# A vision transformer's first image: its preparation spread over all engines, first head's rows written without the DRAM copy

## The chip, the cores and the metric

The kernel runs on one core of a Trainium2 chip. The metric is the device time of one execution in microseconds. Five engines work side by side, each in the order of its own queue, and wait for each other on semaphores: TensorE (PE; its weight loads are PEld), VectorE (DVE), ScalarE (ACT), GpSimd (POOL) and SyncE (SP), which here issues every DMA.

## The reference

Eight images of 3 x 224 x 224 are cut into 3136 patches of 4 x 4, embedded into 128 features, and two class rows are put in front (N = 3138 tokens). One transformer block follows: attention on 8 heads of 16 features, and a network of 16 experts of which one is chosen per image.

```python
h = patches @ W.T + b                        # and two class rows in front
x = layernorm(h)
q, k, v = split(x @ Wqkv.T + bqkv)           # 8 heads of 16
q, k = rope(q), rope(k)                      # each even/odd pair of features turned by its token's angle
attn = softmax(q @ k.T * HEAD_DIM ** -0.5)   # per image and head, 3138 x 3138
h = h + concat(attn @ v) @ Wproj.T + bproj
y = layernorm(h)
scores = softmax(mean(y, tokens) @ Wg + bg); idx = argmax(scores)
out = h + scores[idx] * (y @ We[idx] + be[idx])
```

## The kernel before

Attention is one long pipeline over 8 images x 8 heads. A head's score matrix, laid out as 2 x 25 strips of 1570 queries by 128 keys, is cut into 78 units of 1008 columns. For each unit `qk` (line 1116) computes scores into one of three PSUM buffers S, ScalarE's `exp_unit` (line 653) takes the exponential into a ring E, and `pv` (line 1139) multiplies it with the values. A score's operands QA and KA hold each head's 16 features three times (high and low parts), with two rows of shifts, and all that twice: on partitions 0 to 49 and 64 to 113, so that the two halves of a unit use different row groups of TensorE.

While image b goes through attention, the pieces of image b+1's preparation (`A_PIECES`: embed, rows, value, query, key) and of image b-1's end (`C_PIECES`) are placed between its score groups. Only the first image has nothing to hide behind: its preparation runs ahead of the first score, in this order.

1. SyncE loads pixels and weights (line 379). ScalarE waits for the eight early ones (w_qk the last), squares rows of the weights, and a bound on the scores is worked out that decides (`flag`, `needed`) whether maxima have to be searched; with these inputs they haven't. SyncE, VectorE and TensorE read the flag before they go on.
2. `before_piece` embeds 25 tiles of 128 tokens in seven groups (line 1030), one PO buffer each in turn; VectorE copies a group out to H (line 735) and takes its statistics (line 693). `aggregate` (lines 700 to 713) makes inverse deviations, a column per tile.
3. TensorE turns them into 25 rows of 128, VectorE copies these to RT (line 744), SyncE stores them to DRAM (`store_rows`) and reads them back, spread over 51 partitions (`load_rows`). VectorE multiplies the pixels by them (`scale_job`, line 794). The weights WV and WQK have been folded with the embedding meanwhile.
4. Values: 25 tiles (line 1033), with the bias added by VectorE (line 757).
5. Fourteen chunks of 448 tokens, seven of queries and seven of keys: two half matmuls (line 1040), and on VectorE seven passes: bias (771), swap of neighbouring features (778), product with COS (779) and SIN (780), sum (781), the upper bits (784), the rest (786), into PARTS. The keys use PARTS again, so the first key chunk waits until the queries' stores to `qk_scratch` are done.
6. SyncE stores PARTS by spans of two chunks (`store_parts`, line 421), and reads from DRAM the first head's rows into QA (line 450) and KA (line 458), and the rows of shifts (line 460, zeros here). The first score waits for all of them.

```python
store_parts(0, 0)
sp.wait_ge(qk_stored, 128)
sp.wait_ge(v_stored, 64)
sp.wait_ge(rows_set, 4)
load_queries(0, 0, 0)
store_parts(0, 1)
with sp.If(needed > 0):
    find_maxima(0)
sp.wait_ge(qk_stored, 256)
sp.wait_ge(shift_zeroed, 16)
load_keys(0, 0, 0)
```

SyncE then enters a loop over images and heads, in which it loads the next head's operands (lines 446 to 460) and stores what the current one gives. GpSimd only sets constants at the start and later copies each head's values into VX (line 628).

## Time and profile before

| what | us |
|---|---|
| median of three runs | 4791.28 (4790.34 to 4793.45) |
| profiled execution | 4789.7 |
| its span, first to last instruction | 4787.8 |
| first score matmul | 145.09 |
| exponentials, share of the span | 95% (4543.1 busy on ScalarE) |

The page gives busy time by engine, the chain of work that ended last, and the costliest groups; queries give the same for a stretch, a line or a tile. An engine's busy share is a mean over all stages; the stage touched here is the first 3% of the span.

### The profile page before, as it was taken

The page shows a single profiled execution, that of the slowest core. Times are in us where ns is not written, and L with a number is a line of the kernel's source. Part 1 is how long each engine was busy: PE and PEld are TensorE (multiplying, and loading weights), DVE is VectorE, ACT ScalarE, POOL GpSimd, SP SyncE. Part 2 cuts the span into 40 slices and gives each one's busy share as a digit, 9 for nine tenths or more (in the row PEclk, how much of TensorE's full clock was granted, in tenths as well). Part 3 has the DMA queues.
Part 4 walks back from the last instruction along what each step waited for, and adds up shares of the span by engine and source line. Part 5 has one row for each costly group of instructions (what it writes and reads, how often), then busy time and mean ns, then how long its engine had stood idle before and what let it go on. Part 6 is the DMA issues. An engine that isn't in the chain of part 4 may idle for free.

```text
span 4787.8 us, 109219 instructions
## 1 busy us (share of the span) xinstructions
PE 4544.3 (95%) x44762; PEld 2279.8 (48%) x44762; DVE 1204.9 (25%) x2773; ACT 4543.1 (95%) x5018; POOL 58.7 (1%) x76
## 2 busy tenths in 40 slices
PE   4799999999999999999999999999999999999994
PEld 3444444554445545454444544455444554444442
DVE  6203101243013420135011440124301243001304
ACT  0799999999999999999999999999999999999992
POOL 0000000000000000000000000000000000000000
PEclk9999999999999999999999999999999999999996
DMA  4324323533334432442334432353333442243122
GB/s 143 69 64 95 63 36 71 106 86 55 65 63 109 90 51 50 92 109 61 66 58 104 95 63 49 71 106 85 56 65 62 110 90 46 50 71 73 31 37 66
DMA packets 133878, 351.07 MB, mean 73 GB/s; under 512 B 22157, under 2 KB 94496, under 8 KB 119584
## 3 DMA queue, kind: packets, MB, share of 16 engines
q1 hardware_dynamic: 133328, 343.66, 35.3%
q8 instruction: 354, 5.80, 0.6%
q14 instruction: 196, 1.61, 0.1%
HBM read 224.79 MB, written 118.78 MB: 72 GB/s over the span
## 4 chain that ended last, share of the span: by engine, by line
ACT 44%; PE 43%; issue 9%; DVE 2%; DMA 1%; SPq 0%; DVEq 0%
ACT E L653 44%; PE PO L1139 21%; PE S L1116 18%; PE PO L1063 2%; PE PO L1040 1%; PE PO L1033 1%; PE PO L1030 1%; DMA XNT<-rows_scratch 0%; DMA QA<-shift_scratch 0%; DVE QB L771 0%; DVE QSH L778 0%; DVE PARTS L786 0%; DVE QSH L780 0%; DVE QB L781 0%; DVE QB L779 0%
## 5 line engine op out<-in xcount | busy, mean ns | idle before, releaser
L653 ACT ACTIVATE E<-S 128x1008 f32<-128x1008 f32 x4992 | 4536.6, 1063 | 141.1 <-PE S L1116 136.0
L1139 PE MATMUL PO<-E,VX 128*32 128x393 f32 (+4 forms) x27136 | 2462.4, 480 | 0.0
L1116 PE MATMUL S<-QA,KA 50*128 50x504 f32 (+30 forms) x13120 | 2116.5, 396 | 105.8 <-ACT E L653 42.6
L1116 PEld LDWEIGHTS S<-QA,KA 50*128 50x128 f32 x13120 | 1215.6, 182 | 1334.6 <-ACT E L653 1182.2
L1139 PEld LDWEIGHTS PO<-E,VX 128*32 128x32 f32 x27136 | 825.2, 109 | 928.7 <-issue 439.7
L906 DVE COPY OB<-PO 128x393 f32<-128x393 f32 x128 | 72.7, 568 | 1082.0 <-PE PO L1139 1077.5
L1040 PE MATMUL PO<-XNT,WQK 51*128 51x224 f32 x448 | 133.3, 387 | 30.8 <-DVE QB L771 30.5
L757 DVE TENSOR_TENSOR VRES<-PO,BV 128x512 f32<-128x512 f32 (+1 forms) x56 | 35.4, 634 | 471.7 <-PE PO L1033 471.7
L735 DVE COPY H<-PO 128x512 f32<-128x512 f32 (+1 forms) x56 | 35.5, 634 | 460.2 <-PE PO L1030 459.7
L899 DVE SCALAR_TENSOR_TENSOR VRES<-PO,gcol,VRES 128x512 f32<-128x512 f32 (+1 forms) x56 | 38.6, 693 | 447.0 <-PE PO L1063 446.7
L771 DVE TENSOR_SCALAR QB<-PO,BQK 128x448 f32<-128x448 f32 (+1 forms) x112 | 76.6, 684 | 266.6 <-PE PO L1040 262.6
L876 DVE TENSOR_TENSOR VRES<-PO,H 128x512 f32<-128x512 f32 (+1 forms) x56 | 35.4, 632 | 412.6 <-PE PO L1063 412.5
L1063 PE MATMUL PO<-WP,XN 128*32 128x128 f32 x1584 | 83.0, 291 | 34.5 <-DVE XN L864 33.7
L803 DVE STREAM_TRANSPOSE XNT<-XN 32x800 f32<-32x800 f32 x112 | 112.3, 1003 | 2.5
L1040 PEld LDWEIGHTS PO<-XNT,WQK 51*128 51x128 f32 x448 | 84.8, 204 | 45.2 <-DVE QB L771 37.2
L628 POOL COPY VX<-VH 128x400 f32<-128x400 f32 x64 | 49.5, 773 | 4498.4 <-DMA VH<-v_scratch 3165.5
L1033 PE MATMUL PO<-WV,XNT 51*128 51x128 f32 (+1 forms) x400 | 79.1, 291 | 14.3 <-DVE XNT L794 14.3
L1063 PE MATMUL PO<-WS,XNT 128*32 128x128 f32 x1584 | 82.4, 289 | 1.4 <-DVE VRES L899 1.4
L1033 PEld LDWEIGHTS PO<-WV,XNT 51*128 51x128 f32 (+1 forms) x400 | 72.6, 202 | 20.8 <-issue 14.6
L1030 PE MATMUL PO<-WE,DX 51*128 51x128 f32 (+1 forms) x400 | 79.2, 292 | 0.0
L1030 PEld LDWEIGHTS PO<-WE,DX 51*128 51x128 f32 (+1 forms) x400 | 72.7, 202 | 7.0 <-DVE H L735 0.8
L778 DVE STREAM_SHUFFLE QSH<-QB 128x448 f32<-128x448 f32 (+1 forms) x112 | 74.5, 666 | 0.9
(97 smaller groups left out, 862.0 us busy)
## 6 DMA issues: line engine op xcount, KB each, us to landing
QA<-qk_scratch SPq DMA_DIRECT2D x384, 196.1 KB
KA<-qk_scratch SPq DMA_DIRECT2D x384, 196.1 KB
qk_scratch<-PARTS SPq DMA_DIRECT2D x96, 448.0 KB, 3.0
o_scratch<-OB SPq DMA_DIRECT2D x128, 196.5 KB, 2.0
v_scratch<-VRES SPq DMA_DIRECT2D x32, 400.0 KB, 2.4
VH<-v_scratch SPq DMA_DIRECT2D x64, 200.0 KB, 2.8
DX<-r_scratch SPq DMA_DIRECT2D x48, 196.5 KB
XN<-o_scratch SPq DMA_DIRECT2D x48, 196.5 KB
```

What stands on the lines that cost most here:

```text
L628: nc.gpsimd.tensor_copy(VX[par][:, :, 0:HD], VH[par][:]).then_inc(v_staged, 1)
L653: nc.scalar.activation(E[:, at:at + UW].rearrange("p (n w) -> p n w", w=BW), S[u % SLOTS][:, :, 0:BW], ACT.Exp, scale=SCALE).then_inc(prob ...
L771: nc.vector.tensor_scalar(QB[:, 0:w], bank[:, 0:w], BQK[:, side:side + 1], None, ALU.add).then_inc(a_drained, 1)
L778: nc.vector.stream_shuffle(QSH[:, 0:w], QB[:, 0:w], swap)
L803: last = nc.vector.transpose(XNT[32 * j:32 * j + 32, :].rearrange("p (t c) -> p t c", c=P)[:, :, 32 * i:32 * i + 32], XN[32 * i:32 * i + 3 ...
L906: nc.vector.tensor_copy(OB[:], PO[half][:, 0:JW]).then_inc(o_out[half], 1)
L1030: last = nc.tensor.matmul(bank[0:r, at:at + C], XS[:, t * P:t * P + r], WE[:], start=True, stop=True)
L1033: last = nc.tensor.matmul(bank[0:r, at:at + C], XR[:, t * P:t * P + r], WV[0:FK, :], start=True, stop=True)
L1040: last = nc.tensor.matmul(bank[:, x:y], WQK[0:FK, side, :], XR[:, s + x:s + y], start=True, stop=True)
L1063: last = nc.tensor.matmul(bank[y:y + m, at:at + C], src[:, t * P + y:t * P + y + m], w[:], start=True, stop=True)
L1116: last = nc.tensor.matmul(S[u % SLOTS][0:r, n, at:at + w], KA[par][rows_, kt * P:kt * P + r].bitcast(F32R), QA[par][rows_, q0:q0 + w].bitc ...
L1139: last = nc.tensor.matmul(PO[half][32 * j:32 * j + 32, to:to + c1 - c0], VX[par][0:r, kt, :], E[0:r, c0 % EW:c0 % EW + c1 - c0], start=kt ...
```

## The change

For the first image only:

- w_embed and ident come right behind the pixels, with a semaphore of their own; the flag is read after the preparation.
- WE and the pixels are copied to partitions 64 to 114 as well, and the groups of the embedding alternate between the two row groups and four PSUM banks. ScalarE copies H out and the folded weights; VectorE keeps the statistics.
- The 25 rows of inverse deviations are spread over 51 partitions by TensorE (a column of the identity, broadcast, as weights) into PSUM, and VectorE multiplies the pixels by that. Nothing goes through DRAM.
- A second matmul per chunk gives the swapped features directly (weights with neighbouring columns swapped). ScalarE adds its bias, GpSimd multiplies it by SIN; VectorE adds bias and multiplies by COS in one pass, sums, and splits.
- The last three chunks (of keys) are copied out of PSUM by ScalarE, so that scores may use S.
- SyncE writes the first head's rows from PARTS into QA and KA directly, span by span, and stores the spans for the other heads beside that. The first score waits for the queries, the first four chunks of keys and the shifts; later units wait for the other keys.

The diff, cut to what the text speaks of:

```diff
+        XS2, XR2 = DX[TILE:TILE + FK, :], XNT[TILE:TILE + FK, :]
...
+        RT = QB[TILE:TILE + NT, 0:P]
+        RT_ROWS = QB[TILE:TILE + FK, 0:P]
...
+        WX = [WS[TILE:TILE + FK, :], gb[TILE:TILE + FK, :]]
+        EMBED_PS = [PO[0][:, :], PO[1][:, :], S[2][:, 0, :], S[2][:, 1, :]]
+        WECT_PS, FOLD_PS, ROWS_PS, BOUND_PS = S[0][:, 0, 0:FK], S[1][0:FK, 0, 0:3 * C], S[0][0:NT, 1, 0:P], S[1][0:1, 1, :]
+        SPREAD_PS = [S[0][0:FK, 0, :], S[2][0:FK, 1, :]]
...
+        LATE = 2 * NC - 3
+
+        def late_near(i):
+            return NUM[:, CMAX * (i - LATE):CMAX * (i - LATE) + CHUNKS[i % NC][1]]
+
+        def turned_side(i):
+            if i >= LATE:
+                return NUM[:, CMAX * (i - LATE + 3):CMAX * (i - LATE + 3) + CHUNKS[i % NC][1]]
+            return E[:, CMAX * (i % 3):CMAX * (i % 3) + CHUNKS[i % NC][1]]
...
+        def near_side(i):
+            if i >= LATE:
+                return (QB, QSH)[i % 2][:, 0:CHUNKS[i % NC][1]]
+            return E[:, CMAX * (3 + i % 3):CMAX * (3 + i % 3) + CHUNKS[i % NC][1]]
...
-            for dst, src, arrived in ((WE[:], io["w_embed"], early_in), (WROW, io["w_row"], early_in),
-                             (BQK[:], io["b_qk"], early_in), (HSUM[:], io["head_sum"], early_in),
-                             (ident[:], io["ident"], early_in), (WV[:], io["w_v"], early_in),
+            for dst, src, arrived in ((WE[0:FK, :], io["w_embed"], embed_in), (ident[:], io["ident"], embed_in),
+                             (WROW, io["w_row"], early_in),
+                             (BQK[:, 0:2], io["b_qk"], early_in), (BQK[0:C:2, 2:4], io["b_qk"][1:C:2, :], early_in),
+                             (BQK[1:C:2, 2:4], io["b_qk"][0:C:2, :], early_in), (HSUM[:], io["head_sum"], early_in),
+                             (WV[:], io["w_v"], early_in),
                              (BV[:], io["b_v"].partition_broadcast(P), early_in), (WQK[:], io["w_qk"], early_in),
...
-            sp.wait_ge(bound_step, 10)
-            needed = sp.value_load(flag[0:1, 0:1], min_val=0, max_val=1)
...
-            store_rows(0)
-            load_rows(0)
+            sp.sem_inc(rows_stored, 16)
+            sp.sem_inc(rows_in, 16)
+            sp.wait_ge(h_copied, NG)
             store_h(0)
             sp.wait_ge(xs_ready, NG)
             load_pixels(1)
+            def store_span(side, n):
+                x, y = CHUNKS[QSPAN[n][0]][0], CHUNKS[QSPAN[n][1] - 1][0] + CHUNKS[QSPAN[n][1] - 1][1]
+                for p in range(PARTS_):
+                    sp.dma_start(qk_s[0, side, p, :, x:y], PARTS[:, p, x:y]).then_inc(qk_stored, 16)
+
+            def first_rows(side, n, arrived):
+
+                wait_apart(sp, parts_ready, NC * side + QSPAN[n][1], passed)
+                x, y = CHUNKS[QSPAN[n][0]][0], CHUNKS[QSPAN[n][1] - 1][0] + CHUNKS[QSPAN[n][1] - 1][1]
+                for base in (0, TILE):
+                    for i, at in enumerate(ROWS_AT):
+                        sp.dma_start((QA, KA)[side][0][base + at:base + at + HD, x:y],
+                                     PARTS[0:HD, (Q_PARTS, K_PARTS)[side][i], x:y]).then_inc(arrived, 16)
+
+            def late_keys():
+                for n in (2, 3):
+                    first_rows(1, n, keys_late[n - 2])
+                for n in (2, 3):
+                    store_span(1, n)
+
+            sp.sem_inc(qk_in[0], 16 * LOADS)
             store_v(0)
-            store_parts(0, 0)
-            sp.wait_ge(qk_stored, 128)
-            sp.wait_ge(v_stored, 64)
             sp.wait_ge(rows_set, 4)
-            load_queries(0, 0, 0)
-            store_parts(0, 1)
+            for n in range(4):
+                first_rows(0, n, first_in)
+                store_span(0, n)
+                if n == 1:
+                    sp.wait_ge(v_stored, 64)
+                    sp.dma_start(VH[0][:], v_s[0, :, 0, :, :]).then_inc(v_in[0], 16)
+            sp.wait_ge(bound_step, 10)
+            needed = sp.value_load(flag[0:1, 0:1], min_val=0, max_val=1)
+            for n in range(2):
+                first_rows(1, n, first_in)
             with sp.If(needed > 0):
+                for n in range(2):
+                    store_span(1, n)
+                late_keys()
                 find_maxima(0)
+            sp.wait_ge(shift_zeroed, 16)
+            for base in (0, TILE):
+                sp.dma_start(QA[0][base + SHIFT_AT:base + SHIFT_AT + SHIFT_ROWS, 0:N],
+                             shift_s[0, :, 0:N]).then_inc(first_in, 16)
+            with sp.If(needed < 1):
+                for n in range(2):
+                    store_span(1, n)
+                late_keys()
             sp.wait_ge(qk_stored, 256)
-            sp.wait_ge(shift_zeroed, 16)
-            load_keys(0, 0, 0)
...
+            pool.wait_ge(weights_in, 6 * 16)
+            for i in range(2 * NC):
+                x, w = CHUNKS[i % NC]
+                pool.wait_ge(side_ready, i + 1)
+                nc.gpsimd.tensor_tensor(turned_side(i), turned_side(i), SIN[:, x:x + w], ALU.mult).then_inc(side_turned, 1)
...
+            for g, (t, n) in enumerate(GROUPS):
+                r = LAST if g == NG - 1 else P
+                act.wait_ge(a_issued, g + 1)
+                nc.scalar.activation(H[0:r, 4 * g:4 * g + n, :],
+                                     EMBED_PS[g % 4][0:r, 0:n * C].rearrange("p (t c) -> p t c", c=C),
+                                     ACT.Copy).then_inc(h_copied, 1)
+            act.wait_ge(folded, 6)
+            pairs = [ps.rearrange("p (c two) -> p two c", two=2) for ps in (FOLD_PS[:, C:2 * C], FOLD_PS[:, 2 * C:3 * C])]
+            nc.scalar.activation(WV[0:FK, :], FOLD_PS[:, 0:C], ACT.Copy)
+            nc.scalar.activation(WQK[0:FK, :, :], FOLD_PS[:, C:3 * C].rearrange("p (s c) -> p s c", c=C), ACT.Copy)
+            for side in range(2):
+                wx = WX[side].rearrange("p (c two) -> p two c", two=2)
+                for i in range(2):
+                    last = nc.scalar.activation(wx[:, i, :], pairs[side][:, 1 - i, :], ACT.Copy)
+            last.then_inc(folded, 1)
...
+            for g in range(NG):
+                x, y = 4 * g * P, min(N, 4 * g * P + 4 * P)
+                act.wait_ge(xs_ready, g + 1)
+                nc.scalar.activation(XR2[:, x:y], XR[:, x:y], ACT.Copy).then_inc(xs_copied, 1)
+            for i in range(2 * NC):
+                side = i // NC
+                act.wait_ge(a_issued, 2 * NG + 1 + i + 1)
+                if i >= LATE:
+                    nc.scalar.activation(late_near(i), S[i % 3][:, 0, 0:CHUNKS[i % NC][1]], ACT.Copy)
+                elif i >= 3:
+                    act.wait_ge(parts_ready, i - 2)
+                nc.scalar.activation(turned_side(i), S[i % 3][:, 1, 0:CHUNKS[i % NC][1]], ACT.Identity,
+                                     bias=BQK[:, 2 + side:3 + side]).then_inc(side_ready, 1)
...
+            dve.wait_ge(embed_in, 32)
+            nc.vector.tensor_copy(WE[TILE:TILE + FK, :], WE[0:FK, :])
+            dve.wait_ge(pixels_in, 32)
+            for half in range(2):
+                x, y = NP_ // 2 * half, (NP_ // 2, N)[half]
+                nc.vector.tensor_copy(XS2[:, x:y], XS[:, x:y]).then_inc(doubled, 1)
...
+            def first_statistics(g):
+                dve.wait_ge(h_copied, g + 1)
+                statistics(H, g, GROUPS[g][1]).then_inc(a_drained, 1)
...
+            aggregate(ac, 0)
+            dve.sem_inc(rstd_ready, 1)
+            dve.wait_ge(a_issued, NG + 1)
+            nc.vector.tensor_copy(RT, ROWS_PS).then_inc(a_drained, 1)
...
+            def first_scale(g):
+                x, w = 4 * g * P, min(N - 4 * g * P, 4 * P)
+                dve.wait_ge(spread, g + 1)
+                nc.vector.tensor_tensor(XR[:, x:x + w], XS[:, x:x + w], SPREAD_PS[g % 2][:, 0:w], ALU.mult
+                                        ).then_inc(xs_ready, 1)
...
+            dve.wait_ge(weights_in, 6 * 16)
+            for i in range(2 * NC + 1):
+                if i < 2 * NC:
+                    side, (x, w) = i // NC, CHUNKS[i % NC]
+                    dve.wait_ge(a_issued, 2 * NG + 1 + i + 1)
+                    if i >= 3:
+                        dve.wait_ge(parts_ready, i - 2 if i < LATE + 2 else i - 1)
+                    if i >= LATE:
+                        dve.wait_ge(side_ready, i + 1)
+                    nc.vector.scalar_tensor_tensor(near_side(i), late_near(i) if i >= LATE else S[i % 3][:, 0, 0:w], BQK[:, side:side + 1],
+                                                   COS[:, x:x + w], ALU.add, ALU.mult).then_inc(a_drained, 1)
+                if i > 0:
+                    j = i - 1
+                    side, (x, w) = j // NC, CHUNKS[j % NC]
+                    near = near_side(j)
+                    hi, lo = PARTS[:, 0, x:x + w], PARTS[:, 1, x:x + w]
+                    if side == 1 and x == 0:
+                        dve.wait_ge(qk_stored, 128)
+                        dve.wait_ge(first_in, 16 * 6 * 4)
+                    dve.wait_ge(a_drained, 2 * NG + 1 + j + 1)
+                    dve.wait_ge(side_turned, j + 1)
+                    ac.link(nc.vector.tensor_tensor(near, near, turned_side(j), ALU.add), 0)
+                    ac.link(nc.vector.tensor_scalar(hi.bitcast(U32), near.bitcast(U32), TOP12, None, ALU.bitwise_and), 0)
+                    nc.vector.tensor_tensor(lo, near, hi, ALU.subtract).then_inc(parts_ready, 1)
...
+            def g_first(b, h):
+                return isinstance(b, int) and b == 0 and h == 0
+
             def qk(b, h, u, wait=True):
                 par = h % 2
-                if u == 0:
+                if g_first(b, h):
+
+                    if u == 0:
+                        pe.wait_ge(first_in, 16 * (6 * 4 + 6 * 2 + 2))
+                    last_key = min(P * ((strips_begun(UW * (u + 1)) - 1) % NT) + P, N) - 1
+                    late = next(n for n, (c0, c1) in enumerate(QSPAN) if last_key < CHUNKS[c1 - 1][0] + CHUNKS[c1 - 1][1]) - 1
+                    if late > 0 and strips_begun(UW * (u + 1)) <= NT:
+                        pe.wait_ge(keys_late[late - 1], 16 * 6)
+                elif u == 0:
                     pe.wait_ge(qk_in[par], 16 * LOADS * (HEADS // 2 * b + h // 2 + 1))
...
+            pe.wait_ge(pixels_in, 32)
+            pe.wait_ge(embed_in, 32)
+
+            def first_embedding(g, part):
+
+                t, x, w = 4 * g + part, (XS, XS2)[g % 2], (WE[0:FK, :], WE[TILE:TILE + FK, :])[g % 2]
+                last = nc.tensor.matmul(EMBED_PS[g % 4][0:rows_of(t), part * C:part * C + C], x[:, t * P:t * P + rows_of(t)],
+                                        w, start=True, stop=True)
+                if part == GROUPS[g][1] - 1:
+                    last.then_inc(a_issued, 1)
+
+            for g in range(0, NG, 2):
+                pe.wait_ge(doubled, 1 if 4 * (g + 2) * P <= NP_ // 2 else 2)
+                if g >= 4:
+                    pe.wait_ge(h_copied, g - 2)
+                for part in range(4):
+                    for i in range(g, min(g + 2, NG)):
+                        if part < GROUPS[i][1]:
+                            first_embedding(i, part)
+                if g == 0:
+                    pe.wait_ge(folded, 3)
+                    nc.tensor.transpose(WECT_PS, WEC, ident[0:FK, 0:FK]).then_inc(folded, 1)
...
+            def spread_row(t):
+
+                g = t // 4
+                last = nc.tensor.matmul(SPREAD_PS[g % 2][:, (t % 4) * P:(t % 4) * P + P],
+                                        ident[TILE:TILE + FK, TILE + t:TILE + t + 1].to_broadcast([FK, FK]), RT_ROWS,
+                                        start=True, stop=True)
+                if t in (4 * g + 3, NT - 1):
+                    last.then_inc(spread, 1)
+
+            for t in range(8):
+                spread_row(t)
...
+            pe.wait_ge(folded, 7)
+            for g in range(NG):
+                if g >= 2:
+                    pe.wait_ge(a_drained, NG + 1 + g - 1)
+                for part in range(GROUPS[g][1]):
+                    before_piece(0, NG + 1 + g, PO[g % 2], part)
+                    if 4 * g + 8 + part < NT:
+                        spread_row(4 * g + 8 + part)
+            pe.wait_ge(xs_copied, NG)
+            pe.wait_ge(bound_step, 8)
+            for i in range(2 * NC):
+                side, (x, w) = i // NC, CHUNKS[i % NC]
+                if i >= 3:
+                    pe.wait_ge(a_drained, 2 * NG + 1 + min(i - 2, LATE))
+                    pe.wait_ge(side_ready, i - 2)
+                nc.tensor.matmul(S[i % 3][:, 0, 0:w], WQK[0:FK, side, :], XR[:, x:x + w], start=True, stop=True)
+                nc.tensor.matmul(S[i % 3][:, 1, 0:w], WX[side], XR2[:, x:x + w], start=True, stop=True).then_inc(a_issued, 1)
             pe.wait_ge(bound_step, 10)
             needed = pe.value_load(flag[0:1, 0:1], min_val=0, max_val=1)
...
-            pe.wait_ge(a_drained, NA)
+            pe.wait_ge(side_ready, 2 * NC)
```

## Rows read from the trace of the kernel before

**Rows 1.** The page's head: the span and the number of instructions.

```profile
span 4787.8 us, 109219 instructions
```

**Rows 2.** Busy time by stretch: length; PE, PEld, DVE, ACT, POOL; PEclk, DMA share, GB/s.

```profile
0.00:145.09 145.09, 50.09 (x168) 39.14 (x168) 83.21 (x216) 5.15 (x10) 9.95 (x13) 1.00 0.47 138
145.09:4642.00 4496.91, 4418.55 (x43675) 2197.86 (x43675) 1069.02 (x2420) 4486.01 (x4950) 48.77 (x63) 1.00 0.36 72
```

**Rows 3.** Chain that ended last, first 220 us: start us, length us, what.

```profile
5.99 4.93 DMA WQK<-in_w_qk
...
37.88 1.33 DMA rows_scratch<-QB
39.29 11.55 DMA XNT<-rows_scratch
...
51.80 10.86 PE PO L1033 x48
...
96.09 3.00 DMA qk_scratch<-PARTS
...
130.00 2.24 DMA qk_scratch<-PARTS
...
135.16 9.79 DMA QA<-shift_scratch
145.09 0.80 PE S L1116 x2
```

**Rows 4.** Timeline of the opening: start us, length us, engine, line, operation.

```profile
7.02 2.71 POOL L619 MEMSET KA<- 128x3138 f32 x1
...
26.27 0.69 DVE L735 COPY H<-PO 128x512 f32<-128x512 f32 x1
27.00 0.87 DVE L693 BATCH_NORM_STATS2 STATS<-H 128x6 f32<-128x128 f32 x4
27.98 0.69 DVE L735 COPY H<-PO 128x512 f32<-128x512 f32 x1
...
31.83 1.75 DVE L700 BATCH_NORM_AGGREGATE MV<-STATS 128x2 f32<-128x6 f32 x25
```

**Rows 5.** Timeline, one chunk of queries on VectorE and the next one's start.

```profile
69.73 0.68 DVE L771 TENSOR_SCALAR QB<-PO,BQK 128x448 f32<-128x448 f32 x1
...
72.30 0.62 DVE L781 TENSOR_TENSOR QB<-QB,QSH 128x448 f32<-128x448 f32 x1
72.96 0.39 DVE L784 TENSOR_SCALAR PARTS<-QB 128x448 uint32<-128x448 uint32 x1
73.38 0.63 DVE L786 TENSOR_TENSOR PARTS<-QB,PARTS 128x448 f32<-128x448 f32 x1
74.05 0.68 DVE L771 TENSOR_SCALAR QB<-PO,BQK 128x448 f32<-128x448 f32 x1
```

**Rows 6.** Timeline: GpSimd's copies of values and SyncE's transfers of rows.

```profile
101.97 0.73 POOL L628 COPY VX<-VH 128x400 f32<-128x400 f32 x1 [92.21 <-DMA VH<-v_scratch]
102.36 0.59 DVE L784 TENSOR_SCALAR PARTS<-QB 128x448 uint32<-128x448 uint32 x1
...
132.25 1.26 SPq L458 DMA_DIRECT2D KA<-qk_scratch  x3
...
167.04 0.25 SPq L460 DMA_DIRECT2D QA<-shift_scratch  x1
...
225.06 0.52 POOL L628 COPY VX<-VH 128x400 f32<-128x400 f32 x1 [78.99 <-PE PO L1139]
295.42 0.52 POOL L628 COPY VX<-VH 128x400 f32<-128x400 f32 x1 [69.83 <-PE PO L1139]
```

**Rows 7.** Line 1116 from 145 to 149 us: ns min/median/max, starts, forms.

```profile
L1116 PE MATMUL S<-QA,KA x15: 246/642/786, 145.1 to 148.8; 50*128 50x504 f32 x9, 50*128 50x58 f32 x1, 50*128 50x446 f32 x1, 50*128 50x116 f32 x1
```

**Rows 8.** ScalarE's groups by shape: busy us, mean ns; idle before, releasers.

```profile
L653 ACT ACTIVATE E<-S 128x1008 f32<-128x1008 f32 x4992 | 4536.6, 1063 | 141.1 <-PE S L1116 136.0 <-issue 0.3
L634 ACT ACTIVATE XN<-XN 128x128 f32<-128x128 f32 x1 | 0.3, 309 | 8.9 <-DMA WQK<-in_w_qk 8.9
```

More of the change, by code:

```diff
@@ L308, in vit_tower @@
         xs_ready = sem("xs_ready")
+        first_in = sem("first_in")
+        keys_late = [sem(f"keys_late{i}") for i in range(2)]
+        doubled = sem("doubled")
+        h_copied = sem("h_copied")
+        spread = sem("spread")
+        xs_copied = sem("xs_copied")
+        side_ready = sem("side_ready")
+        side_turned = sem("side_turned")
         parts_ready = sem("parts_ready")
@@ L1029, in before_piece @@
                         if kind == "embed":
-                            last = nc.tensor.matmul(bank[0:r, at:at + C], XS[:, t * P:t * P + r], WE[:],
+                            last = nc.tensor.matmul(bank[0:r, at:at + C], XS[:, t * P:t * P + r], WE[0:FK, :],
                                                     start=True, stop=True)
@@ new lines, in _ @@
+            for g in range(0, NG, 2):
[9 more added lines that the diff above has]
+                    nc.tensor.transpose(WECT_PS, WEC, ident[0:FK, 0:FK]).then_inc(folded, 1)
+                if g == 4:
+                    pe.wait_ge(folded, 5)
+                    pe.wait_ge(early_in, 8 * 16)
+                    nc.tensor.matmul(FOLD_PS[:, 0:C], WECT, WV[:], start=True, stop=True)
+                    nc.tensor.matmul(FOLD_PS[:, C:3 * C], WECT, WQK[:, :, :].rearrange("p s c -> p (s c)"),
+                                     start=True, stop=True).then_inc(folded, 1)
```

93 lines of the change are left out of this document (44 added, 49 removed).

## The prediction

> **What bounds the kernel now.** I read the page's head first [rows 1], then the busy time by stretch [rows 2], then the chain of work that ended last [rows 3], then the timeline of the opening. From 145.09 us on ScalarE is busy for 4486.0 of 4496.9 us with exponentials: that stretch is bound by them, and the diff leaves its 4992 exponentials, its matmuls and its tail as they are. Before 145.09 ScalarE works for 5.2 us and VectorE for 83.2 of 145.1: there the first image is prepared, and nothing overlaps it. So a change to the opening moves everything behind it by as much as it moves the first score matmul. The question is one number: when does the first score start, instead of at 145.09? The chain [rows 3] shows what it waits for now: weights until 10.92, the embedding and its statistics until 37.88, the row of inverse deviations through DRAM and back until 50.84 (1.33 + 11.55 us), values from 51.80 to 62.66, fourteen chunks of queries and keys on VectorE with a pause in the middle for the stores of the queries (96.09 to 99.09), then key rows back from DRAM until 144.95.
>
> **Embedding.** The change sends w_embed and ident right behind the pixels and lets TensorE start on those. The trace has no wait on the pixels alone. Bounds: they were issued by 2.9 us and precede w_qk, which landed at 10.92 [rows 3], so they land before that; I take 8.5. VectorE then doubles WE and the pixels onto partitions 64 to 114 before the first matmul. A one-input pass of VectorE in SBUF takes 0.39 us for 448 columns [rows 5], a tensor copy of 1568 about 1.0 (an estimate from that row, with some 0.15 of it taken as fixed). GpSimd's memset of KA runs until 9.73 [rows 4]; I let the copies wait for it, so half the pixels are doubled at 10.7 (9.7 if not).
>
> A group of four tiles takes TensorE 1.71 us (copies start at 26.27 and 27.98 [rows 4]), 0.427 a tile. Groups now go in pairs on row groups 0 and 64. That such pairs run side by side is shown for the scores: the first two, of 504 columns on those same two row groups, end together after 0.80 us [rows 3], where the median one of that stretch takes 0.64 [rows 7]. They are another data type, so I take side by side, with one after the other as the far bound (+5 us). Pairs: 10.7 to 12.4, a transpose, to 14.7, to 16.4, the folded weights (384 columns at that rate and two waits, 1.6) to 18.0, the last tile to 18.5. ScalarE copies groups out at about 0.64 us each (between 0.31 for 128 columns and 1.06 for 1008 [rows 8]). VectorE has only statistics left, 0.87 a group [rows 4], and ends them about 19.4. From there to the row of deviations in SBUF the before took 31.83 to 37.88, 6.0 us [rows 3, 4], and nothing in it changes but the bank: 25.3 instead of 37.8, **12.5 us** gained.
>
> **Scaling.** The DRAM round trip (37.88 to 50.84, 13.0 us) goes; 25 little matmuls spread the row over partitions. At 0.427 each, four give 1.7 us, the product 0.69: first scaled columns at about 28.0. TensorE does eight of them and the bound's two matmuls before the first value: 29.0. ScalarE's norms for the bound come after its copies, beside VectorE's statistics and aggregate, and have until 28 for it. The values took 10.86 us [rows 3], bound by TensorE; the other 17 spreading matmuls stand between them on the other row group: nothing if side by side, 17 x 0.427 = 7.3 if not. I take nothing: values end at 39.7, where the before had them end at 62.66. VectorE has two passes of 0.7 a group there, under TensorE's 1.71, and hides.
>
> **Chunks.** A chunk cost VectorE 4.32 us (69.73 to 74.05 [rows 5]). Left are four of its seven passes: bias and cosine (as line 771, 0.68 and a gap of 0.05), and to the next start each sum 0.66, mask 0.42, difference 0.67: 2.48. ScalarE takes the swapped half from a second matmul (the same columns of weights, swapped) with its bias, about 0.6, and GpSimd multiplies it by the sines. TensorE's two matmuls of a chunk, 448 columns each at 0.427 for 128, are 1.5 us and a tail side by side, 3.0 and a tail in sequence. GpSimd's multiplication of 448 elements does not occur before. Its copy of 400 takes 0.52 alone [rows 6]; with two inputs I bound it between 0.58 (as a copy) and 1.16 (twice that), and take 1.0, as two inputs are nearer two copies. So VectorE sets the pace, unless it and GpSimd hold each other up. At 101.97 the rows show that they can: the copy took 0.73 instead of 0.52, and VectorE's mask beside it 0.59 instead of 0.39 [rows 5, 6]. Bounds for the period: 2.48 (no hold-up), 3.5 (all of GpSimd's 1.0 added). I take 2.85: GpSimd hides under the pass that reads PSUM (0.73), and the rest, with a little loss, is added.
>
> The Trainium skill speaks against this part: "SBUF — State Buffer", section "Who interferes with whom", says that a VectorE instruction with two SBUF inputs, or in a two-port mode, and a GpSimd instruction that reads SBUF exclude each other for the whole instruction. The lengthened pair at 101.97 agrees with it. By the "GPSIMD Engine Reference", section 3.1, a two-input operation is 1.96 times VectorE's, an estimate of 1.2 us here, and the period would be about 3.0.
>
> The first chunk: matmuls to 41.6, ScalarE to 42.3, GpSimd to 43.3, VectorE's three last passes to 45.4. Query chunk 7 ends at 45.4 + 6 x 2.85 = 62.5. Then VectorE stands, as now, until the queries have left PARTS. What SyncE issues for a span: six row transfers and two stores at 0.42 each [rows 6], 3.4 us. Span 3 waits for chunk 6 (59.7), span 4 is issued from 63.2 to 66.6, and a store lands in 2.2 to 3.0 [rows 3]: 69.1, a pause of some 6 us. The transfers of rows are new on this queue: behind them stand only the span's stores, and VectorE is who waits. Four key chunks follow, the first with its inputs ready: 4 x 1.75 + 3 x 0.73 + 1.3 for GpSimd = 10.5, to 79.6. This is the point where the first scores used to wait for three chunks more.
>
> **Last rows.** SyncE issues six row transfers (2.65), passes a branch (not on the path now; I take 0.5), issues two shift rows (0.6), and they land about 1.8 later (1.33 for the row of 12.5 KB and more [rows 3]): **85.2**. Bounds: 1.3, and the 9.79 us that the shift rows took behind 1.2 MB of key rows in the before; these are a third of the bytes from SBUF, so I stay near the lower. TensorE and VectorE read the flag later now; TensorE's copy of that is hidden behind the 6 us in which it waits for rows. The three late chunks end about 87, their rows land by 95. The scores first need them after 14 strips of 1570 columns, 22 exponentials at 0.91 us (70.36 us per head [rows 6] over 78), at 105. That cover is 10 us; each microsecond beyond it would cost one. SyncE enters its loop at about 95, 10 us after the first score, where now it stands ready before it. It then loads head 1, which took until 167.3 [rows 6], 22 us behind the first score, and is needed 70 us behind it. ScalarE, VectorE and GpSimd have nothing of image 2 waiting in that time.
>
> **Sum.** 145.1 - 85.2 = 59.9 us less. The profiled execution took 4789.7 (span 4787.8 and 1.9 around it): 4729.8; the median of the runs is 1.6 above it, so **4731**.
>
> **Rivals.** (a) The row groups don't run side by side in this data type. Then embedding +5.0, values +7.3, the first chunk +1.5 and each chunk at 3.0 or a little more, +2: the first score at 101, **4747**. For: no such pair of it in the trace. Against: the score pair. (b) GpSimd's whole multiplication holds VectorE, as it would where it gets in between two of VectorE's passes that need both: a period of 3.5, six times 0.65 before the pause and four times 0.7 after it: 7 us later, **4738**. For: 101.97. Against: GpSimd runs up to two chunks ahead, and its turn falls on the pass that reads PSUM. The rule quoted above allows both courses: it leaves open which of the two engines starts first. (c) The rows that the change sends "straight" are no faster than those from DRAM, being 16 partitions each, six at a time and behind the stores: 9.8 us for the last rows and as much for the pause: 12 later, **4743**. (d) Slower: SyncE is one queue in order, and head 1's operands stand behind the late keys and their stores. Head 1 can start 70.4 us after the first score. From SyncE's entry to its loop at 95 and 22 us of loading there is a slack of 39. Only if the late keys' waits held it for 39 + 59.9 + 9.6 = 109 us would the time be more than 0.2% up, **4801** and beyond; half of that only eats the gain. Nothing in the trace lasts that long: VectorE's chunks are 2.5 to 3.5 each. (e) The opening is hidden anyway, or the change undoes itself: about **4791**. The idle ScalarE in [rows 2] speaks against it.
>
> **How the numbers follow.** Forecast 0.58, (a) 0.10, (b) 0.18, (c) 0.10, (d) 0.02, (e) 0.02. Lower end: no hold-up (-3), copies not held by the memset and pixels a little sooner (-2), matmuls quicker than 0.427 a tile where they are packed more densely than now, which the trace cannot show (-4 at most, VectorE's passes being next): 4722, and 4720 with the lower bound on landing. Upper end takes in (a), (b), (c): 4750. 0.2% is 9.6 us, about what a measurement of this kernel can tell from no change; all but (d) and (e) are beyond it: faster 0.96, same 0.02, slower 0.02.
>
> **What would show it.** In the changed kernel's chain: statistics done near 19.4, deviations near 25.3, first value near 29, first chunk's difference near 45, a pause of about 6 us at 63 to 69, the first score near 85. The matmuls of a pair overlapping within 0.1 us decides (a); the start-to-start time of a chunk on VectorE and the length of GpSimd's passes decide (b); the gap between the last difference needed and the first score decides (c); an idle ScalarE at 20, 30 or 70 us behind the first score would be the late keys or head 1. I am wrong in kind if the exponentials' own stretch (4496.9 us) changes by more than 2 us.

## The result and the profile after

The changed kernel takes **4753.84 us** (median of six runs, 4751.65 to 4755.07) against 4791.28 before: ratio 0.9921, 95% interval 0.9908 to 0.9934. That is 37.4 us less, where 60 were forecast, and above the forecast's upper end of 4750. The profiled execution took 4752.44 us with a span of 4750.7 (before: 4787.8 [rows 1]). Busy time by stretch, with the columns of [rows 2], cut at the first score as there:

```profile
0.00:107.49 107.49, 58.49 (x216) 34.35 (x217) 61.59 (x155) 23.74 (x47) 27.52 (x27) 0.62 0.50 149
107.49:4604.50 4497.01, 4418.67 (x43674) 2197.73 (x43675) 1068.61 (x2420) 4485.52 (x4950) 50.00 (x63) 1.00 0.36 72
```

The first score starts at 107.49 instead of 145.09, which is 37.6 us sooner. The second line is the second line of [rows 2] again: as long, with ScalarE busy for 4485.5 us instead of 4486.0. So the whole gain, and the whole of what is missing, lies ahead of the first score. The chain that ended last, of the opening (start us, length us, what), answers to [rows 3]:

```profile
10.77 2.08 PE PO L1321 x16
...
23.98 0.42 PE S L1185
...
24.85 3.62 PE S L1350 x16
...
28.65 0.72 PE PO L1193 x2
29.37 0.59 PE S L1350 x2
29.97 0.72 PE PO L1193 x2
...
50.39 0.59 PE S L1350 x2
50.98 3.49 PE PO L1193 x15
...
79.92 0.59 SPq L573
...
86.97 2.23 DMA qk_scratch<-PARTS
89.22 0.64 DVE E L1099
...
99.59 0.83 DVE PARTS L1101
...
104.79 2.57 DMA QA<-shift_scratch
...
107.49 0.80 PE S L1287 x2
```

The DRAM round trip is gone from it, and the shift rows take 2.57 us instead of 9.79. In the round trip's place stands a stretch of 22 us (28.65 to 50.98) in which two value matmuls (line 1193) and two spreading matmuls (line 1350) take turns; the last values follow alone, to 54.47. Set beside the marks of the prediction:

| mark (us) | forecast | measured | step longer by |
|---|---|---|---|
| deviations in SBUF | 25.3 | 24.70 (a copy of 0.28 from 24.42) | -0.6 |
| last value | 39.7 | 54.47 | **+15.4** |
| first chunk's difference | 45.4 | 61.55 (60.07 + 1.48) | +1.4 |
| query chunk 7 | 62.5 | 79.40 (78.77 + 0.63) | +0.75 |
| end of VectorE's pause | 69.1 | 89.22 | +3.2 |
| key chunk 4 | 79.6 | 100.42 | +0.7 |
| first score | 85.2 | 107.49 | +1.5 |

The last column is each step's length less its forecast length; it adds up to 22.3 us, the distance of the forecast from the result.

### The profile page after: what moved, and what is told of

Read it like the earlier page. It is cut to its first block, busy times and chain, and to the rows that moved or that the text cites. A ratio compares the mean times of both kernels' runs of the same rounds, so it can differ in the third digit from the quotient of the medians.

```text
span 4750.7 us, 109396 instructions
## 1 busy us (share of the span) xinstructions
PE 4552.9 (96%) x44812; PEld 2274.9 (48%) x44812; DVE 1182.9 (25%) x2712; ACT 4561.3 (96%) x5055; POOL 77.5 (2%) x90
## 4 chain that ended last, share of the span: by engine, by line
PE 45%; ACT 44%; issue 9%; DVE 2%; DMA 1%; SPq 1%; DVEq 0%; ACTq 0%
ACT E L759 44%; PE PO L1310 22%; PE S L1287 18%; PE PO L1223 2%; PE PO L1200 1%; PE PO L1193 1%; PE PO L1190 0%; PE S L1350 0%; SPq L573 0%; DVE PARTS L1100 0%; DVE STATS L799 0%; DMA DX<-r_scratch 0%; PE S L1235 0%; DVE XN L824 0%; DVE E L1099 0%
## 5 line engine op out<-in xcount | busy, mean ns | idle before, releaser
L759 ACT ACTIVATE E<-S 128x1008 f32<-128x1008 f32 x4992 | 4536.3, 1067 | 20.9 <-PE S L1287 15.4
L1287 PE MATMUL S<-QA,KA 50*128 50x504 f32 (+29 forms) x13120 | 2116.5, 396 | 90.4 <-ACT E L759 43.5
L1200 PE MATMUL PO<-XNT,WQK 51*128 51x224 f32 x392 | 108.0, 355 | 0.0
L1200 PEld LDWEIGHTS PO<-XNT,WQK 51*128 51x128 f32 x392 | 68.2, 187 | 5.8
L1223 PEld LDWEIGHTS PO<-WP,XN 128*32 128x32 f32 x1584 | 34.8, 111 | 72.2 <-issue 62.0
L1190 PE MATMUL PO<-WE,DX 51*128 51x128 f32 (+1 forms) x350 | 67.8, 273 | 0.0
```

The source lines that it names most:

```text
L759: nc.scalar.activation(E[:, at:at + UW].rearrange("p (n w) -> p n w", w=BW), S[u % SLOTS][:, :, 0:BW], ACT.Exp, scale=SCALE).then_inc(prob ...
L1190: last = nc.tensor.matmul(bank[0:r, at:at + C], XS[:, t * P:t * P + r], WE[0:FK, :], start=True, stop=True)
L1200: last = nc.tensor.matmul(bank[:, x:y], WQK[0:FK, side, :], XR[:, s + x:s + y], start=True, stop=True)
L1223: last = nc.tensor.matmul(bank[y:y + m, at:at + C], src[:, t * P + y:t * P + y + m], w[:], start=True, stop=True)
L1287: last = nc.tensor.matmul(S[u % SLOTS][0:r, n, at:at + w], KA[par][rows_, kt * P:kt * P + r].bitcast(F32R), QA[par][rows_, q0:q0 + w].bitc ...
```

## Experiments

Three steps were to be explained, and the expectations take their theories from here. A: spreading and value matmuls stay apart because their weights have different widths, 51 and 128 columns. C: GpSimd's product of the sines lengthens VectorE's own passes, so that it gives nothing. D: SyncE's issues, each longer than the 0.42 us assumed, set the pause and the tail; E, the rival of D: the transfers or their landing set them. The marks below are starts of the first score. Each time is one execution, but for the last two kernels, of which four were timed; the changed kernel's own six lie within 3.4 us of each other, and the first scores of two executions of one and the same kernel 0.7 us apart (90.52 and 89.86 below).

**Spreading weights 128 wide.** The same column of the identity is broadcast to 128 columns instead of 51; the 77 surplus rows of the product are not read.

```diff
-        SPREAD_PS = [S[0][0:FK, 0, :], S[2][0:FK, 1, :]]
+        SPREAD_PS = [S[0][:, 0, :], S[2][:, 1, :]]
...
-   ident[TILE:TILE + FK, TILE + t:TILE + t + 1].to_broadcast([FK, FK]), RT_ROWS,
+   ident[TILE:TILE + FK, TILE + t:TILE + t + 1].to_broadcast([FK, P]), RT_ROWS,
```

> The weights that spread a row are 128 columns wide instead of 51 (the same column of the identity, broadcast further; the product takes the same 51 partitions). Theory A: on TensorE, a change of the weights' width between neighbouring matmuls (51 columns for a spread row, 128 for a value) keeps the two row groups from running side by side and costs extra at each change. Then with equal widths the values run from 28.6 to about 39 us instead of 54.3, the first score comes at about 92.5 instead of 107.5, and the time is about 4739. Theory B: the 17 spreading matmuls cost their own time wherever they stand, because two row groups don't run side by side here for whatever reason. Then nothing changes: 4754.

Measured: first score 90.52 (17.0 us sooner), 4737.56 us. The timelines of TensorE at the first values show why, first of the changed kernel, then of this one (start us, length us, engine, line, operation, weights and shapes):

```profile
28.58 0.79 PE L1193 MATMUL PO<-WV,XNT 51*128 51x128 f32 x2
29.30 0.66 PE L1350 MATMUL S<-QB,ident 51*51 51x128 f32 x2
29.90 0.79 PE L1193 MATMUL PO<-WV,XNT 51*128 51x128 f32 x2
30.62 0.66 PE L1350 MATMUL S<-QB,ident 51*51 51x128 f32 x2
```

```profile
29.37 0.42 PE L1193 MATMUL PO<-WV,XNT 51*128 51x128 f32 x1
29.37 0.42 PE L1350 MATMUL S<-QB,ident 51*128 51x128 f32 x1
29.58 0.42 PE L1193 MATMUL PO<-WV,XNT 51*128 51x128 f32 x1
29.59 0.42 PE L1350 MATMUL S<-QB,ident 51*128 51x128 f32 x1
```

A tile is two matmuls on each line. In the changed kernel a tile and its spreading take 1.32 us (28.58 to 29.90), one after the other; with equal widths a value and a spreading matmul start together, 0.21 us apart from the next pair, and a tile takes 0.42: the spreading is free. The granted clock is 0.50 (the 1.2 GHz level) for both in these 2 us, so the clock is not the difference. A holds.

**Four spreads behind four values.** Nothing is left out; the turns are only longer.

```diff
                 for part in range(GROUPS[g][1]):
                     before_piece(0, NG + 1 + g, PO[g % 2], part)
+                for part in range(GROUPS[g][1]):
                     if 4 * g + 8 + part < NT:
                         spread_row(4 * g + 8 + part)
```

> The same matmuls as in the changed kernel, but a group's four spreading matmuls stand behind its four values instead of between them: some 9 changes of width instead of 34. A pair of one value and one spread row takes 1.31 us now, where two of them one after the other would be 0.85, so a change costs some 0.23 by theory A: the values end about 5.5 us sooner, the first score is at about 102, the time about 4748. Theory B (each spread row costs its time wherever it stands): no change, 4754.

Measured: first score 102.30, 4747.33 us. Its timeline of TensorE:

```profile
29.14 2.07 PE L1193 MATMUL PO<-WV,XNT 51*128 51x128 f32 x8
31.14 1.94 PE L1350 MATMUL S<-QB,ident 51*51 51x128 f32 x8
33.02 2.07 PE L1193 MATMUL PO<-WV,XNT 51*128 51x128 f32 x8
```

Four tiles with their spreads take 3.88 us (29.14 to 33.02) with two changes of width; in the changed kernel they take 4 x 1.32 = 5.28 with eight. Six changes cost 1.40, so one costs 0.23 us (all at a granted clock of 0.50). Without any, a tile would take 1.32 - 2 x 0.23 = 0.86, twice 0.43. So the 15.4 us fall into two halves: 17 tiles x 0.43 = 7.3 for not running side by side, and 17 x 2 x 0.23 = 7.8 for the changes themselves.

**The row through DRAM again.** Spreading is undone alone: `store_rows` and `load_rows` are back, VectorE multiplies in SBUF.

```diff
-            sp.sem_inc(rows_stored, 16)
-            sp.sem_inc(rows_in, 16)
-            sp.wait_ge(h_copied, NG)
+            store_rows(0)
+            load_rows(0)
             store_h(0)
...
-                    if 4 * g + 8 + part < NT:
-                        spread_row(4 * g + 8 + part)
```

> One part undone: the row of inverse deviations goes through DRAM again as in the kernel before, and no spreading matmul is issued; all else as changed. As forecast the spreading was worth 13 us, so this would put the first score at 120 and the time at 4767. By what the changed kernel's trace shows (values end at 54.3), the round trip of 13 us from 24.7 and 10.9 us of values end at about 49: the first score at about 102, the time about 4748.5, so that the spreading as built costs 5 us net.

Measured: first score 103.31, 4747.75 us. The part of the change that was to save 13 us loses 4.2 as built (107.49 - 103.31); with equal widths it gains 12.8 (103.31 - 90.52; a part of that is the clock's, see the end).

**Sine product on VectorE, and left out.** First GpSimd only signals and VectorE does the product; then nobody does.

```diff
-  nc.gpsimd.tensor_tensor(turned_side(i), turned_side(i), SIN[:, x:x + w], ALU.mult).then_inc(side_turned, 1)
+  pool.sem_inc(side_turned, 1)
...
+  ac.link(nc.vector.tensor_tensor(turned_side(j), turned_side(j), SIN[:, x:x + w], ALU.mult), 0)
```

(The last line is in the first of the two only.)

> GpSimd's multiplication by the sines goes to VectorE (one more pass of about 0.65 us a chunk); GpSimd only passes the semaphore on. Theory C: GpSimd's 1.13 us and VectorE's two-input and mask passes exclude each other, so that GpSimd's help is worth no more than the pass it saves: the period of a chunk stays at 3.0 (2.40 + 0.65), the time within 1.5 us of 4754. Rival: GpSimd hides most of its work; then the period grows to about 3.6, and the time by 5 to 8 us.

> The multiplication by the sines is left out for the first image (GpSimd only passes the semaphore on). It measures what GpSimd's work takes from VectorE. Theory C (they exclude each other): a chunk's period falls from 3.0 to about 2.40, VectorE's mask from 1.05 to 1.2 back to 0.39. The first score moves less than the 14 x 0.6 of that, because SyncE's issuing then sets the pause: about 3.8 us, to 103.7, the time about 4750. Rival (VectorE is slow for its own reasons, such as waits for semaphores): the period stays at 3.0, 4754.

Measured: 106.53 and 4753.52 us; 101.96 and 4747.23 us. VectorE's masks by line (count, ns min/median/max, starts, shapes) in the changed kernel, with the product on VectorE, and without it:

```profile
L1100 DVE TENSOR_SCALAR PARTS<-E x11: 393/1052/1208, 59.0 to 98.5; 128x448 uint32<-128x448 uint32 x10, 128x450 uint32<-128x450 uint32 x1
```

```profile
L1101 DVE TENSOR_SCALAR PARTS<-E x11: 393/394/587, 60.1 to 98.2; 128x448 uint32<-128x448 uint32 x10, 128x450 uint32<-128x450 uint32 x1
```

```profile
L1100 DVE TENSOR_SCALAR PARTS<-E x11: 393/394/395, 59.2 to 93.8; 128x448 uint32<-128x448 uint32 x10, 128x450 uint32<-128x450 uint32 x1
```

A mask beside GpSimd's product takes 1.05 us instead of 0.39: 0.66 more, about what the product costs VectorE itself (its two-input passes on 448 columns take 0.61 to 0.63). C holds: handing the product to GpSimd gains nothing here, and the product as a whole is worth 5.5 us at the first score (3.8 were expected).

**Half of the row transfers issued by ScalarE.** For everything that the first score waits for, the rows on partitions 64 to 113 go by ScalarE's queue.

```diff
-                for base in (0, TILE):
+                for base in (0, TILE)[0:1 if arrived is first_in else 2]:
...
+            def act_rows(side, n):
+                act.wait_ge(parts_ready, NC * side + QSPAN[n][1])
...
+                    act.dma_start((QA, KA)[side][0][TILE + at:TILE + at + HD, x:y],
+                                  PARTS[0:HD, (Q_PARTS, K_PARTS)[side][k], x:y]).then_inc(first_in, 16)
```

> Half of the first head's row transfers (those to partitions 64 and up) are issued by ScalarE instead of SyncE, which both do at the same time; the transfers are the same. Theory D: SyncE's 0.63 us for each issue sets the end of the pause and the last rows. Then the pause ends about 4.6 us sooner (84.6 instead of 89.2), the last rows 1.9 sooner again: the first score at about 101, the time about 4747.3. Rival E: the transfers themselves, 16 partitions each, are what takes the time: the first score stays at 107.5, 4754.

Measured: first score 105.79, 4756.92 us. D had promised 101. The timeline at the first query span and at the last one, which sets the pause, and VectorE's start behind it:

```profile
64.90 1.89 SPq L573 DMA_DIRECT2D QA<-PARTS  x3
...
64.93 2.13 ACTq L744 DMA_DIRECT2D QA<-PARTS  x3
...
79.76 3.33 ACTq L744 DMA_DIRECT2D QA<-PARTS  x3
81.02 3.89 SPq L573 DMA_DIRECT2D QA<-PARTS  x3
...
87.82 0.62 DVE L1110 TENSOR_TENSOR E<-E 128x448 f32<-128x448 f32 x1 [7.58 <-DMA qk_scratch<-PARTS]
```

In the first three spans the two queues issue side by side: six issues last 2.2, 2.1 and 2.4 us, where one queue takes 3.8, 3.7 and 4.1 in the changed kernel; in the tail they last 2.1 (99.05 to 101.13) instead of 3.67. In the last query span they don't: SyncE comes to it at 81.02, behind two stores that took 1.73 us instead of 1.06, single issues last up to 1.85, and the six take 5.15 us (79.76 to 84.91) instead of 4.58. So the pause ends 1.4 us sooner, not 4.6. In the tail the issues win 1.6 us, but the shift rows' issue takes 0.3 more and their landing 1.0 more (3.57 instead of 2.57), which leaves 0.3. What slows those issues and that landing, the runs don't show. And this kernel is slower although its first score comes 1.7 us sooner: the stretch behind it lasts 4755.1 - 105.79 = 4649.3 us instead of 4643.2. About 2.2 of these 6 us are at its start, where ScalarE falls 4.5 us short of full use up to 130 us against 2.25 (a granted clock of 0.72 on the mean between 105 and 130, against 0.80). The rest stays open; it is one execution, and the kernel with both remedies below doesn't show it.

**First score waits for the late keys.** The third part of the change, undone alone.

```diff
+                        pe.wait_ge(keys_late[0], 16 * 6)
+                        pe.wait_ge(keys_late[1], 16 * 6)
```

> The first score waits for the late keys as well, all else as changed. If finishing the last three chunks beside the first scores is worth what the trace says (their rows are issued until 117.6 and land some 2.3 later), the first score comes at about 120 and the time is about 4766. If it is worth nothing (a wait of the same length further on), 4754.

Measured: first score 118.64, 4765.23 us. Not waiting for three chunks of keys is worth 11.2 us at the first score and 11.4 in time: nothing of it is given back when the late keys are needed.

**What an issue costs.** The key rows once with half their columns, once with half their partitions.

```diff
+                        z = y if side == 0 else x + (y - x) // 2
-                        sp.dma_start((QA, KA)[side][0][base + at:base + at + HD, x:y],
-                                     PARTS[0:HD, (Q_PARTS, K_PARTS)[side][i], x:y]).then_inc(arrived, 16)
+                        sp.dma_start((QA, KA)[side][0][base + at:base + at + HD, x:z],
+                                     PARTS[0:HD, (Q_PARTS, K_PARTS)[side][i], x:z]).then_inc(arrived, 16)
```

> Each of the 24 key-row transfers of the first head carries only the first half of its span's columns; the rest of KA keeps the ones it was filled with, so half of the first head's keys are left out. Their count and their sixteen rows stay. Question: what sets the 0.59 us that SyncE takes to issue one (median 589 ns for the keys, as for the queries). If it is the transfer itself: about 0.3, the six issues behind the last key difference take 1.9 instead of 3.6, and from that difference's end to the first score go 5.4 us instead of 7.1. If it is set by the transfer's rows, or is the same for any such transfer: 0.59 and 7.1, first score at 107.5, time 4753.

```diff
+                        d = HD if side == 0 else HD // 2
-                        sp.dma_start((QA, KA)[side][0][base + at:base + at + HD, x:y],
-                                     PARTS[0:HD, (Q_PARTS, K_PARTS)[side][i], x:y]).then_inc(arrived, 16)
+                        sp.dma_start((QA, KA)[side][0][base + at:base + at + d, x:y],
+                                     PARTS[0:d, (Q_PARTS, K_PARTS)[side][i], x:y]).then_inc(arrived, 16)
```

> Each of the 24 key-row transfers of the first head carries all its columns but only 8 of its 16 partitions; the other key rows keep the ones they were filled with, so half of the first head's key channels are left out. If the 0.59 us of an issue go by partitions: about 0.3 (or 0.25 fixed and 0.17 for eight rows, 0.42), and the first score comes 1 to 1.8 us sooner, at 105.7 to 106.5. If the issue costs the same for any such transfer: 0.59 again, as in the run with half the columns, and the first score at 107.5. If bytes decide, both this run and the one with half the columns fall to about 0.3 to 0.4.

Measured: 107.48 and 4752.25 us; 107.55 and 4751.52 us. The keys' issues by line, in the changed kernel, with half the columns, with half the partitions:

```profile
L573 SPq DMA_DIRECT2D KA<-PARTS x24: 508/589/1457, 94.6 to 117.0; - x24
```

```profile
L574 SPq DMA_DIRECT2D KA<-PARTS x24: 507/589/1767, 94.6 to 116.1; - x24
```

```profile
L574 SPq DMA_DIRECT2D KA<-PARTS x24: 624/625/1577, 94.4 to 117.6; - x24
```

Half the bytes make no issue shorter, whether columns or partitions are halved. An issue costs about 0.6 us in all three, so its price goes by the transfer; fewer transfers were not tried, nor smaller ones of the queries. The size of D's price stands, and E falls for the keys' issues; the remedy that D suggested, a second queue, shortens the issuing by about 40% in the first three spans and the tail, but gave 1.7 of the 6.5 us promised.

**Both remedies.** The edits of equal widths and of ScalarE issuing half of the rows together; and equal widths alone once more.

> The spreading weights 128 columns wide, and half of the row transfers issued by ScalarE. If theories A and D hold and add up: the first score at about 86, the time about 4732.5, ratio to the kernel before 0.988. If only A holds 4739, if only D 4747, if neither 4754.

> The kernel of e1_wide once more, timed in rounds, to price its parts beside e8_both, which issues half of the query rows from ScalarE on top of it (4734.15). If those issues are worth what the pause lost in one look (1.4 to 1.7 us), 4736 to 4738; if they are worth nothing, 4734.

Measured: 4734.15 us (4733.45 to 4734.65, first score 88.65), ratio 0.9881, interval 0.9864 to 0.9897; and 4736.22 us (4735.06 to 4736.39, first score 89.86), ratio 0.9885, interval 0.9868 to 0.9901. Both beat the kernel before and the changed one, whose interval they don't touch. Between the two, the first score comes 1.2 us sooner with the second queue and the time is 2.1 us lower, as expected if those issues are worth something; but the two were timed beside different executions of the kernel before (4790.73 and 4791.28), and the intervals overlap almost wholly, so a gain from the second queue is likely and not shown. Behind their first scores they take 4643.4 us each (4732.0 - 88.65 and 4733.3 - 89.86); the changed kernel takes 4643.2.

## Why the prediction was right or wrong

**Right: what bounds it and where the gain lies.** A microsecond at the first score was a microsecond of the whole: 37.6 us sooner there, 37.1 less span (4787.8 - 4750.7). Behind the first score, the late keys and head 1's operands cost nothing. Rival (d) is out: 4497.01 us of exponentials' stretch again, with 4485.5 busy. The run that waits for the late keys puts that part at 11.4 us.

**Right: the embedding.** Pairs of this data type on two row groups do run side by side: 16 matmuls in 2.08 us in the chain, one each 0.13 us with a median length of 417 ns, where one row group gave one each 0.23 (48 in 10.86 [rows 3]) of the same length. The deviations were in SBUF 0.6 us ahead of the forecast, the first value at 28.58 instead of 29.0. The reason given against rival (a) holds for it, and for the chunks too (lines 1378 and 1379 start together at 68.09, 1.11 us each).

**Wrong: the step "the other 17 spreading matmuls stand between them on the other row group: nothing if side by side, 17 x 0.427 = 7.3 if not. I take nothing".** It cost 15.4 us, 69% of the miss. The condition was named, but two things were overlooked. First, the pair's weights were of two shapes, 51 x 128 and 51 x 51, and the evidence from the score pair [rows 3, 7] was of two equal ones. Rival (a) tied it to the data type, so embedding and values were to stand or fall together; they didn't. Second, the far bound of 7.3 was no bound: it priced matmuls in sequence and left out what changing from one shape to the other costs, another 7.8. The Trainium skill has the rule ("TensorEngine Tiling (Array Packing)", section "Key Properties"): changing the tiling mode, not just the tile, drains TensorE, and different tiles can run in parallel. The runs agree with both halves: 0.42 us a tile with equal widths, 1.32 with unequal ones, 0.23 a change. That weights of 51 and of 128 columns are two such modes is inferred from these runs; that the width decides is shown.

**Mis-sized: the issues of the rows.** "Six row transfers and two stores at 0.42 each" took a price from transfers out of DRAM [rows 6]. From PARTS to QA and KA an issue has a median of 0.59 us. Span 4 began 2.3 us behind query chunk 7 (81.72 against 79.40; forecast 0.7), since span 3's six issues and two stores were still going, and its own, up to the last store, lasted 5.2 (81.72 to 86.97; forecast 3.4); that store landed in 2.2, as forecast: the pause ended 3.2 us late. In the tail the six took 3.67 instead of 2.65, and the shift rows landed in 2.57 instead of 1.8; the branch cost 0.3 instead of 0.5: +1.5 together. Rival (c), rows that land as slowly as those from DRAM, did not come: a pause of 9.8 us from query chunk 7 to its end (79.40 to 89.22) instead of 6.6 is the issues' doing.

**Near in number by luck, wrong in place: the chunks.** 2.98 us a chunk for the forecast's 2.85, inside its bounds of 2.48 and 3.5. But two errors offset each other: without the product the period is 2.21 (line 1087 starts at 60.21 and 62.42 in the run that leaves it out), below the bound called "no hold-up", as the passes overlap a little; and the hold-up is 0.77, not 0.37. Rival (b), GpSimd's whole multiplication on top, was the nearer mechanism, though its 3.5 did not come. The place was wrong: GpSimd's product falls not under the pass that reads PSUM but beside the mask, which it nearly triples. VectorE's timeline over one period, beside GpSimd's product:

```profile
61.47 0.67 DVE L1087 SCALAR_TENSOR_TENSOR E<-S,BQK,COS 128x448 f32<-128x448 f32 x1
...
62.06 0.61 DVE L1099 TENSOR_TENSOR E<-E 128x448 f32<-128x448 f32 x1
...
62.35 1.30 POOL L697 TENSOR_TENSOR E<-E,SIN 128x448 f32<-128x448 f32 x1 [1.29 <-ACT E L747]
...
62.70 1.20 DVE L1100 TENSOR_SCALAR PARTS<-E 128x448 uint32<-128x448 uint32 x1
63.94 0.63 DVE L1101 TENSOR_TENSOR PARTS<-E,PARTS 128x448 f32<-128x448 f32 x1
64.48 0.68 DVE L1087 SCALAR_TENSOR_TENSOR E<-S,BQK,COS 128x448 f32<-128x448 f32 x1
```

By these lengths the sum (line 1099) holds GpSimd until 62.67, then GpSimd holds the mask (line 1100) for the rest of its turn: the product ends at 63.65, the mask 0.25 later. ScalarE's pass that feeds GpSimd waits for the difference that VectorE has just finished (three chunks back, `parts_ready`), so the next product comes at the same place again. The first chunk was 1.4 us late too: its mask beside GpSimd took 1.05, its difference 1.48. The rule of the Trainium skill that the prediction quotes ("SBUF — State Buffer", section "Who interferes with whom") agrees with this course, and the estimate of 3.0 from its "GPSIMD Engine Reference", section 3.1, was closer than mine.

With equal widths the first score comes at 89.86 or 90.52, so some 5 us beyond the forecast 85.2 are left, mostly for the issues and the hold-ups.

## What to carry over

Before taking two matmuls on different row groups as parallel, compare their weights' shapes in the trace, the width too; if they differ, make them equal, even with columns that nobody reads (17.6 us here, 4753.84 to 4736.22, for three edited lines, of which up to 3.5 may be the clock's), or group them. A far bound has to price the change between two modes, not only the sum of both. Work handed to GpSimd is worth what is left after its hold on VectorE's passes (here the mask's, 0.39 to 1.05 us), and row transfers like these are priced by their number, not by their bytes.

## Unexpected in the hardware

The granted clock of TensorE differs in the opening. Before, the records show 1.00 from 0 to 145.09 [rows 2]; after, the windows show this (columns as in [rows 2]):

```profile
10.70:18.70 8.00, 6.58 (x55) 5.85 (x55) 6.57 (x30) 4.54 (x14) 0.00 (x0) 1.00 0.97 377
18.70:24.80 6.10, 0.41 (x1) 0.12 (x1) 4.89 (x42) 3.83 (x9) 0.00 (x0) 0.54 1.02 415
28.50:51.00 22.50, 22.50 (x73) 12.69 (x71) 5.79 (x9) 3.08 (x5) 0.00 (x0) 0.50 0.00 1
60.20:68.00 7.80, 3.09 (x14) 0.92 (x10) 7.66 (x11) 1.73 (x3) 3.32 (x3) 0.94 0.51 165
```

It fell while TensorE worked for 0.41 of 6.10 us and stayed at 0.50 through 22.5 us in which it was always busy with the alternating pairs; it was at 1.00 again from about 60 to 67 us, and at 0.50 from 68 to 114 us. With equal widths it rose at about 34.7 us, and the spacing of the pairs fell from 0.21 to 0.11 us there. Half of the 50 value matmuls were still to come, so at most 25 x 0.10 = 2.5 us are the clock's; the first chunk, too, came 6.1 us behind the last value (44.73 - 38.64) instead of 7.1. That makes at most 3.5 of the 17 us that equal widths gain; why the clock rose there and not here is not shown.

The kernel before had a tile of values every 0.43 us under a recorded 1.00, the pace of single values at 0.50 in the changed kernel. The lengths of these matmuls speak against the record (ns min/median/max; the opening alone, then all eight images of the same kernel):

```profile
L1033 PE MATMUL PO<-WV,XNT x50: 417/417/577, 51.8 to 62.7; 51*128 51x128 f32 x48, 51*66 51x128 f32 x2
```

```profile
L1033 PE MATMUL PO<-WV,XNT x400: 267/269/577, 51.8 to 3760.0; 51*128 51x128 f32 x128, 51*66 51x128 f32 x6
```

In the opening no value takes less than 417 ns, as at 0.50 in the changed kernel; over all images the median is 269, as with equal widths once their clock had risen. So by its pace the kernel before ran its values at the lower level too, and the 1.00 of [rows 2] ahead of the first score can't be relied on, nor the 1.00 from 10.70 above, under which the embedding's median is 417. The forecast's 0.427 a tile was a price at that level. So the clock explains nothing of the 15.4 us: the values of before and after went at one pace.
